# Third unit's attention values copied out of PSUM by VectorE, with a new order of the first attention's work

**Profiler page.** How to read it: one execution, slowest core, us unless ns; L and a number is a source line. 1 busy time by engine, 2 the same in 40 slices (tenths; PEclk the granted TensorE clock), 3 DMA queues, 4 the chain that set the end, 5 groups by cost and what they waited for, 6 DMA issues and landing times.

```text
span 131.3 us, 2979 instructions; the slowest of 8 cores (129.2 to 131.3 us)
## 1 busy us (share of the span) xinstructions
PE 113.5 (86%) x1131; PEld 66.3 (51%) x1139; DVE 78.3 (60%) x240; ACT 75.6 (58%) x182; POOL 32.5 (25%) x70
## 2 busy tenths in 40 slices
PE   7998688959999786989797899996669997999992
PEld 2765333322233243465453499842134554899992
DVE  1406859988999133348942485734799521687720
ACT  4556469996889741347792067125065791199900
POOL 8958999970000000218000100110000000100000
PEclk9999999995999999999999999999999999999999
DMA  4479976000000000000358999940000000000000
GB/s 126 126 144 267 288 157 224 11 0 0 5 2 0 0 5 0 0 0 5 120 98 128 143 309 389 302 164 0 2 0 5 0 5 0 0 0 7 0 0 20
DMA packets 7486, 10.02 MB, mean 76 GB/s; under 512 B 680, under 2 KB 4784, under 8 KB 7472
## 3 DMA queue, kind: packets, MB, share of 16 engines
q1 hardware_dynamic: 7056, 9.44, 27.7%
q10 hardware_dynamic: 416, 0.39, 1.0%
HBM read 9.37 MB, written 0.46 MB: 75 GB/s over the span
## 4 chain that ended last, share of the span: by engine, by line
PE 68%; DVE 15%; ACT 11%; issue 4%; DVEq 0%; POOL 0%; ACTq 0%; POOLq 0%
PE PS L1015 12%; PE PS L1177 10%; PE PS L1326 9%; PE PS L1348 6%; PE PS L1155 6%; PE PS L1115 5%; ACT prob L585 4%; DVE mst L793 4%; DVE junk L787 3%; PE PS L1070 3%; PE PS L1341 3%; DVE mst L791 2%; PE PS L1106 2%; PE PS L1137 2%; PE PS L1190 1%
## 5 line engine op out<-in xcount | busy, mean ns | idle before, releaser
L585 ACT ACTIVATE prob<-PS 128x512 f32<-128x512 f32 x56 | 30.3, 595 | 10.9 <-PE PS L1155 10.6
L1015 PE MATMUL PS<-warm 128*128 128x512 bf16 x85 | 24.6, 407 | 2.9 <-DVE mst L787 1.1
L791 DVE TENSOR_REDUCE mst<-PS 128x1 bf16<-128x512 f32 x32 | 20.2, 685 | 2.6 <-PE PS L1115 2.4
L431 POOL TENSOR_TENSOR rs<-mv,minus_half 128x1 f32<-128x1 f32 (+1 forms) x5 | 2.9, 579 | 73.0 <-DVE mv L713 73.0
L1177 PE MATMUL PS<-prob,Vop 128*9 128x128 f32 (+1 forms) x320 | 16.8, 322 | 0.6 <-ACT osb L591 0.3
L1015 PEld LDWEIGHTS PS<-warm 128*128 128x128 bf16 x93 | 9.3, 108 | 11.2 <-issue 2.9
L1155 PE MATMUL PS<-Qop,Kop 64*128 64x128 bf16 (+1 forms) x160 | 11.5, 246 | 3.8 <-ACT prob L585 1.9
L1115 PE MATMUL PS<-Kop,Qop 64*128 64x512 bf16 (+1 forms) x64 | 11.2, 368 | 1.0 <-ACT Qop L571 0.6
L1155 PEld LDWEIGHTS PS<-Qop,Kop 64*128 64x128 bf16 x160 | 4.9, 94 | 12.5 <-ACT prob L585 8.4
L787 DVE CUSTOM_DVE_ANT_0 junk<-PS,mask_qk 128x512 bf16<-128x512 f32 x16 | 10.1, 688 | 1.3 <-PE PS L1115 1.3
L1326 PE MATMUL PS<-xT,w1s 128*128 128x128 f32 x80 | 10.8, 278 | 0.0
(11 more groups left out here) (212 smaller groups left out, 176.8 us busy)
## 6 DMA issues: line engine op xcount, KB each, us to landing
w1s<-in_w SPq DMA_DIRECT2D x1, 2064.0 KB, 13.7
w2s<-in_w SPq DMA_DIRECT2D x1, 2048.0 KB, 19.0
w1s<-in_w SPq DMA_DIRECT2D x1, 1032.0 KB, 11.7
w2s<-in_w SPq DMA_DIRECT2D x1, 1024.0 KB, 15.5
Kop<-kept_k SPq DMA_DIRECT2D x12, 64.0 KB
pack_middle_rows<-in_middle_rows SPq DMA_DIRECT2D x1, 584.0 KB, 8.6
pack_middle<-in_middle SPq DMA_DIRECT2D x1, 448.0 KB, 7.2
kept_k<-kparts SPq DMA_DIRECT2D x1, 384.0 KB, 2.7
```

The source lines that it names most:

```text
L585: S.activation(prob[:, u % 2, (2 * k + s % 2) * BANK:(2 * k + s % 2 + 1) * BANK], PS[:, score_place(i, s), :], ACT.Exp, scale=a.exp_scale) ...
L791: V.tensor_reduce(mst[:, g, b, column:column + 1], PS[:, bank, :], AX.X, ALU.max).then_inc(a.turn_done, 1)
L1015: mm(PS[:, bank, :], repeated(P), repeated(BANK), start=True, stop=True)
```

**Timings so far.**

| | before |
|---|---|
| time, three runs | 133.19, 133.7, 140.28 us, median 133.7 |
| profiled execution | 133.1 us, span 131.3 us (cores 129.2 to 131.3) |
| busy share of the span: PE, DVE, ACT | 86%, 60%, 58% |
| first attention, exponentials | from 25.82 to 47.23 us |
| PE busy and granted clock, 25 to 30 us | 3.21 of 5 us, 0.97 |
| the same, 30 to 35 us | 5.00 of 5 us, 0.69 |
| DVE busy, 25 to 30, 30 to 35, 35 to 41 us | 4.41 of 5, 4.24 of 5, 6.00 of 6 us |
| ACT's copy of one unit's values in the first attention | 0.37 us |

**Reference program.**

```python
x = x + L0_xattn(layernorm(x), ctx, key padding mask)     # 16 heads of 8, q and k normed by head
x = x + L0_ffn(layernorm(x))                              # block: self-attention, norm, top-2 of 8 experts, norm
x = x + L1_xattn(layernorm(x), ctx, ctx, full mask)       # 16 heads of 8
x = x + L1_ffn(layernorm(x))                              # top-1 of 8 experts, GELU
# each attention: softmax(q @ k.T) @ v, then an output projection
```

**Modification.** The copy of unit 2's values goes from ScalarE to VectorE in all three attentions, ahead of VectorE's normalisations; ScalarE's copy of unit 3 waits for it, to keep the count of the semaphore in order. In the first attention VectorE also takes operand piece 10, two turns move behind the first score step, the transposes to tokens of units 0 and 1 move to step 14 and unit 2's behind the last value steps, one value tile moves from step 12 to 13, and three turns and the tail get more fills. ScalarE's dummy exponential, which loads the table, moves ahead of the first operand copies. In the third attention the transposes of unit 0 move from step 7 to step 6.

```diff
--- before.py
+++ after.py
@@ -43,7 +43,8 @@
 FRONT_FILLS = (8, 1, 2, 0, 2, 0, 0, 0, 0, 5, 6, 0)
 PIECES_FIRST = 3
 TURN_BANKS = 4
-TAIL_FILLS = ((0, 0, 0), (0, 1, 1), (0, 2, 0))
+UNIT_BY_DVE = 2
+TAIL_FILLS = ((0, 2, 1), (0, 1, 1), (0, 2, 0))
 NORM_FILLS = ((9, 3, 5), (10, 0), (3, 9, 2, 6), (1,))
 RAW = 2
 QUARTERED_FROM = 0
@@ -291,26 +292,26 @@
              (1, 2, 0, 6), (1, 3, 0, 7)),
             ((1, 0, 0, 4), (1, 1, 0, 5), (1, 2, 0, 6), (1, 3, 0, 7)),
         )
-        ACT_MOVES = ((1, 2, 3, 4, 5, 7, 6, 9, 8, 11, 10),
+        ACT_MOVES = ((1, 2, 3, 4, 5, 7, 6, 9, 8, 11),
                      (0, 1, 3, 4, 6, 5, 7),
                      (0, 2, 1, 3))
-        DVE_MOVES = ((0,),
+        DVE_MOVES = ((0, 10),
                      (2,),
                      ())
-        ACT_MOVED = ((11, 11, 11, 11, 11, 11, 11, 11, 11, 11, 11, 11, 11, 11, 11, 11),
+        ACT_MOVED = ((10, 10, 10, 10, 10, 10, 10, 10, 10, 10, 10, 10, 10, 10, 10, 10),
                      (7, 7, 7, 7),
                      (4, 4, 4, 4, 4, 4, 4, 4))
-        DVE_MOVED = ((1, 1, 1, 1, 1, 1, 1, 1, 1, 1, 1, 1, 1, 1, 1, 1, 1, 1, 1, 1, 1, 1, 1, 1),
+        DVE_MOVED = ((1, 1, 1, 1, 1, 1, 1, 2, 2, 2, 2, 2, 2, 2, 2, 2, 2, 2, 2, 2, 2, 2, 2, 2),
                      (1, 1, 1, 1, 1, 1, 1, 1),
                      (0, 0, 0, 0, 0, 0, 0, 0, 0, 0, 0, 0))
-        TURNS_MADE = ((8, 8, 9, 11, 12, 14, 15, 17, 18, 20, 21, 23, 23, 24, 24, 24),
+        TURNS_MADE = ((6, 8, 9, 11, 12, 14, 15, 17, 18, 20, 21, 23, 23, 24, 24, 24),
                       (6, 7, 8, 8),
                       (5, 7, 9, 11, 11, 12, 12, 12))
         LATE_TURNS = ({12: 24}, {}, {1: 8, 4: 12})
-        VALUES_MADE = ((0, 0, 0, 0, 1, 2, 3, 4, 5, 6, 7, 8, 10, 12, 12, 16),
+        VALUES_MADE = ((0, 0, 0, 0, 1, 2, 3, 4, 5, 6, 7, 8, 9, 11, 12, 16),
                        (0, 2, 4, 8),
                        (0, 2, 4, 6, 8, 8, 12, 16))
-        EVACUATED = ((16, 24, 28, 32),
+        EVACUATED = ((16, 24, 30, 32),
                      (4, 6, 8, 8),
                      (6, 10, 14, 16))
         ROWS_LATE = (1, 1, 1)
@@ -373,8 +374,8 @@
                 return FREE_BANKS[s]
             return (4, 5, 7)[s % 3]
 
-        TOKENS_EARLY = (3, 2, 3)
-        FILLS = {(0, 0): 3, (0, 2): 3, (0, 5): 1, (0, 6): 1, (1, 0): 2, (1, 2): 2, (2, 1): 3, (2, 3): 2}
+        TOKENS_EARLY = ({14: (0, 1)}, {3: (0, 1)}, {6: (0,), 7: (1, 2)})
+        FILLS = {(0, 0): 3, (0, 2): 3, (0, 5): 1, (0, 6): 1, (0, 7): 1, (0, 8): 1, (0, 9): 1, (1, 0): 2, (1, 2): 2, (2, 1): 3, (2, 3): 2}
         VALUE_BANK = (6, 6, 6, 3)
         TOKEN_BANK = ((0, 1, 2, 6), (0, 1, 2, 6), (2, 7, 6, 0))
         FREE_BANKS = {12: 0, 13: 1, 14: 4, 15: 5}
@@ -588,6 +589,8 @@
             def evacuate(i, u):
                 a = A[i]
                 act.wait_ge(a.pv_done, a.u0 + u + 1)
+                if u == UNIT_BY_DVE + 1:
+                    act.wait_ge(a.o_ready, a.u0 + u)
                 S.copy(osb[:, u, 0:a.nq], PS[:, VALUE_BANK[u], 0:a.nq]).then_inc(a.o_ready, 1)
 
 
@@ -599,7 +602,7 @@
                     moved = ACT_MOVED[i][s // 2]
                     exps(i, s)
                     for u in range(UNITS):
-                        if EVACUATED[i][u] == s + 1:
+                        if EVACUATED[i][u] == s + 1 and u != UNIT_BY_DVE:
                             evacuate(i, u)
                 act.wait_ge(a.att_ps, a.turn)
                 S.mul(attT[:, 0:a.nq], PS[:, 0, 0:a.nq], ISQ if i == 2 else 1.0).then_inc(a.att_ready, 1)
@@ -654,9 +657,9 @@
             middle_part(0, 0)
             high_part_normed(1)
 
+            S.activation(unused[:], eps[:, 0:1], ACT.Exp)
             act.wait_ge(dve_const, 4)
             pieces(0, 0, PIECES_FIRST)
-            S.activation(unused[:], eps[:, 0:1], ACT.Exp)
             attention(0)
             act.wait_ge(A[2].proj_ps[0], 1)
             S.activation(kfull2[:], PS[:, 3, :], ACT.Identity, bias=pack["bk2"]).then_inc(k2_full, 1)
@@ -826,7 +829,14 @@
                     else:
                         max_rows(i, n, g)
 
+            def evacuate(i, u):
+
+                a = A[i]
+                dve.wait_ge(a.pv_done, a.u0 + u + 1)
+                V.tensor_copy(osb[:, u, 0:a.nq], PS[:, VALUE_BANK[u], 0:a.nq]).then_inc(a.o_ready, 1)
+
             def normalised(i):
+                evacuate(i, UNIT_BY_DVE)
                 for u in range(UNITS):
                     normalise(i, u)
 
@@ -1203,8 +1213,6 @@
                 build(0, 8, 10)
                 turn_step(0, 4)
                 build(0, 10, 12)
-                turn_step(0, 5)
-                turn_step(0, 6)
 
             def start_self():
                 build(1, 0, 2)
@@ -1225,7 +1233,7 @@
                 turn_step(2, 3)
                 turn_step(2, 2)
 
-            STARTED = (7, 4, 4)
+            STARTED = (5, 4, 4)
 
 
             def attention(i):
@@ -1239,11 +1247,9 @@
                     for turn in range(made, TURNS_MADE[i][n]):
                         turn_step(i, turn)
                     made = TURNS_MADE[i][n]
-                    if n == steps - 1:
-
+                    for u in TOKENS_EARLY[i].get(n, ()):
                         pe.wait_ge(a.turn_done, slots(i, len(TURNS[i])))
-                        for u in range(TOKENS_EARLY[i]):
-                            to_tokens(i, u)
+                        to_tokens(i, u)
                     for value in value_tiles[valued:VALUES_MADE[i][n]]:
                         value_step(i, *value)
                     valued = VALUES_MADE[i][n]
@@ -1251,7 +1257,7 @@
                         turn_step(i, turn)
                     made = LATE_TURNS[i].get(n, made)
                 keep_warm(TAIL_FILLS[i][0], 5)
-                for u in range(TOKENS_EARLY[i], UNITS):
+                for u in range(sum(len(units) for units in TOKENS_EARLY[i].values()), UNITS):
                     to_tokens(i, u)
                 keep_warm(TAIL_FILLS[i][1], 5)
                 pe.wait_ge(a.norm_done, a.u0 + UNITS)
```

**After the run.** Run time went down by 0.8%.

The changed kernel takes 0.992 of the time before, 95% interval 0.9897 to 0.9941: 1.1 us less, 132.2 us against 133.3. 131.7 us was predicted, with 129.9 to 133.6. The ratio leaves out a group of slow executions (137 us and more with the changed kernel, in most of which two cores of one die had a mean clock of 0.92; 138 us and more with the kernel before), which were 13 of 26 with the changed kernel and 5 of 26 before, so that its plain median over all executions, 135.2 us, lies above the 133.4 us of before, and whether the change has a part in that was not tested.

What follows compares the result with a forecast made beforehand. VectorE was taken as the tighter engine up to 42.4 us in the first attention. Order gave 0.2 - 0.7 - 0.5 = -1.0 us, clock -0.8, later attentions 0 +- 0.2: 133.5 to 131.7 us, range 129.9 to 133.6.

Steps and rivals of the forecast that it cites:

- way to a slower kernel: Handover: VectorE's late copy and evacuation starve TensorE, a second slow-clock stretch of 1.7 us falls there; about 135.5 us, slower 0.05.
- The clock term: First attention: extra fills and earlier scores close TensorE's gaps; even chances the 1.7 us slow stretch goes, -0.8 us on average.
- The order term: First attention: last maximum 0.2 us later, last exponential 0.7 sooner after it, value products 0.5 gained; -1.0 us in all.
- VectorE's last maximum: First attention: with the operand copy on VectorE, between 0.7 us later and 0.4 earlier, likely 0.2 later.
- The last exponential: End of first attention: one value tile ahead of the transposes, ScalarE rid of a 0.37 us copy; 0.7 us sooner after last maximum.
- The value products at the end: End of first attention: half of the last 32, held up by six transposes, could begin before the last exponential; about 0.5 us.
- The first exponential: Start of first attention: table load moved, one operand copy to VectorE, scores not behind two turns; exponentials about 0.9 us earlier.
- The copy of unit 2's values: On VectorE: ScalarE rid of 0.37 us, within the first attention's 0.7 us; second and third attention 0 +- 0.2 us.
- The third attention: Second and third attention: VectorE's copy precedes normalisations with time to spare, ScalarE's was barely on the path; 0 +- 0.2 us.

**Why the prediction came true in its total and not in its terms.**

The prediction had 1.0 us from a better order of the first attention and, with even chances, 1.7 us from a stretch of low clock that would go. Its range and sign held, but the gain is made of the second term alone: 131.7 us was forecast and 132.2 measured, 1.1 us less than before. That the total came so near is in part luck: the gain of order was missing, and the clock gave about 1.0 us where its even chances had put 0.8.

**Main cause.** The changed kernel loses TensorE's clock on far fewer cores. Before, 136 of 192 cores had a mean clock of 0.987 or less, and in the profiled execution the loss lay near 30 us, on core 2 behind 4 us in which TensorE was idle for 1.8. After, 6 of 120 did. The time is that of the slowest core, and in the kernel before each of 24 executions had at least one core with such a loss. Taking the three extra fills (matmuls on constants at three turns of the first attention) out of the changed kernel made it 134.3 us, slower than the 133.5 us measured beside it for the kernel before, with 28 of 40 cores below the full clock. The fills are necessary. They are not enough: put alone into the kernel before, they gave 134.8 us, and three cores of its profile then had the lower clock at 50 us instead, behind another sparse passage. The prediction's way to a slower kernel had named such a stretch at the end of the stage, though from another cause; in the changed kernel's profile it did not come.

With the changed kernel's fills at the end of the attention as well, the kernel before took 134.0 us against 133.6, no gain that can be measured; but its four executions without a core at a mean clock of 0.974, a loss twice as deep as that of 0.987, took 132.5 to 132.9 us and its five with one 133.9 to 134.5. Which part of the new order, beside the fills, keeps the deeper losses away was not tried alone; it is neither the copy of unit 2's values nor the two moved turns, since with either of them put back no core of the executions compared lost clock (0 of 32 and 0 of 24).

**The clock term** had the right mechanism and place. The chances given, even that the stretch goes on all cores, can't be judged by one outcome (6 of 120 cores still lost clock), and its size was too high. The prediction names spans of 131.3 and 129.2 us beside its 1.7 us; these differ by 2.1, and the means of the four cores with the loss and the four without, 131.1 and 129.5, by 1.6. Counted from VectorE's first maximum, the low stretch costs 0.9 to 1.2 us (32.3 to 32.6 us to the residual addition on four cores, 31.36 at full clock); the rest of the difference is mainly that those cores reached the stage later, at 19.2 to 19.4 us, where three of the others did at 18.6 to 18.8.

**The order term** missed: -1.0 us expected in the first attention, +0.18 measured on cores at full clock (31.36 to 31.54 us). The runs split it: the fills alone cost 0.37 us in the old order (31.73 us), the new end with the rest of the change but the two turns gives 0.53 back (31.20), and the two moved turns take 0.34 (31.54). The fills' cost in the old order was put at nothing. Its three parts:

- VectorE's last maximum was to come 0.2 us later. It came 0.70 later. The prediction charged VectorE's 0.74 us copy and credited the earlier scores. But those scores stand ahead of a turn that VectorE needs, and it waited 0.82 us there. Giving this copy back to ScalarE changed almost nothing (22.60 us instead of 22.64); giving the turns their old place won 0.32 us and made the whole kernel 131.6 us. The 0.38 us left are what the fills alone cost in the kernel before (21.94 to 22.32 us). The two costs do not simply add: with the turns moved, taking the fills out won nothing (22.64).
- The last exponential was to follow the last maximum 0.7 us sooner. It followed 0.06 sooner (4.65 us against 4.71 on full-clock cores). The wait of VectorE for the last row maxima did shrink, from 0.89 to 0.47 us, but behind it TensorE was busy all of 42 to 46 us (3.27 of 4 before), with transposes to tokens of 0.66 us between the last score steps, and ScalarE waited 0.22 and 0.38 us for scores. That these transposes are the reason was not tried alone; ScalarE's copy is not, as giving it back changed nothing.
- The value products at the end were to win 0.5 us. From the last exponential to the residual addition it went from 4.71 to 4.25 us: 0.46, as sized.

**The first exponential** was to come 0.9 us earlier and came 0.70 earlier, and nothing followed from it: with the first exponential 0.69 us later, in the run with the turns in their old place, the stage was 0.34 us shorter. In that run the table was still loaded early and the first exponential came at 6.39 us, as before the change (6.40): in the old order the load had cost nothing. Giving the operand copy back to ScalarE put it at 6.24 us.

**The copy of unit 2's values**, which names the change, was taken as neutral within 0.2 us in the later attentions and as part of the 0.7 us in the first. With the copies back on ScalarE the kernel took 132.25 us, the same. VectorE's copy of 128x256 took 0.42 us where ScalarE's takes 0.37.

**The third attention** won 0.24 us (29.40 to 29.16 us), where the prediction allowed 0.2 for the second and third together; the second took 20.19 us in both. The gain stays with the copies back on ScalarE and is absent when only fills are added to the kernel before. What is left of the change there is that the transposes of unit 0 come one step earlier; that this is the cause was argued, not tried alone.

**Still open:** why the same instructions keep the clock on one core and lose it on the next. Late cores lose it more often, but lateness alone does not decide: in the profile of the kernel before the losers began their first maximum at 19.22 to 19.42 us and three of the others at 18.55 to 18.75, yet core 7 began at 19.28 and kept the clock; without the three fills the changed kernel lost it on the two cores that began last, at 19.56 and 19.59 us. The Trainium skill, in "TensorE: Matmul & The Clock Gate" (Part 1, What's actually happening), says that this gate has two states only, half and full, and runs on a rhythm of its own that no kernel start resets, so that the number of matmuls at the lower clock differs between runs of one kernel. The traces agree as far as they go: at 30 to 32 us of one execution core 5 was granted 1.00 and core 2 0.50. The rhythm itself is shown by no run here.

**What to carry to other kernels.**

Where the time is the slowest core's, first see whether the slowest core did the same work at a lower clock, and measure a stage from a landmark inside the core, not by its span. When a fill has saved the clock in one sparse passage, the loss may turn up behind another, so look for all of them, and count cores over many executions, as one profile shows too few. When work is moved ahead for one engine, ask what stands behind it in TensorE's queue: here the earlier exponentials were worth nothing and the maxima delayed by the two moved turns cost 0.34 us of the stage, which came back when that part alone was undone.

**What the runs showed of the hardware.**

- In the changed kernel without its three fills, the clock of core 1 fell not in the sparse passage but behind it: granted 1.00 at 26 to 30 us with TensorE busy for 2.48 us, then 0.55 and 0.59 over the next 8 us, with TensorE busy for 3.51 and 4.00 us of each four. This core took 34.08 us from first maximum to residual addition instead of 31.52.
- In the changed kernel's profile one core still lost clock, earlier than the cores in the profile of before (granted 0.67 at 16 to 20 us and 0.87 at 20 to 23 us); it reached the residual addition 31.97 us after the first maximum, 0.43 more than its neighbours.
